# Graph network with experts: residual kept in memory, four gather buffers, no index copies

**Profile.** One profiled execution on the slowest core, in us unless ns is written; L12 is line 12 of the kernel. 1 busy time (PEld: TensorE's weight loads), 2 busy tenths in 40 slices (PEclk: granted clock), 3 DMA queues, 4 the chain that ended last, 5 costly groups with the idle time before them and its releaser, 6 DMA issues.

```text
span 607.7 us, 14517 instructions
## 1 busy us (share of the span) xinstructions
PE 469.6 (77%) x3793; PEld 446.6 (73%) x3794; DVE 443.6 (73%) x1817; ACT 345.6 (57%) x986; POOL 389.3 (64%) x380
## 2 busy tenths in 40 slices
PE   0688989999999798888485899999888888887000
PEld 0577989999899788878485899899777777776000
DVE  3575796999899989887766644444688788788654
ACT  1133436463645344344263567667898999998543
POOL 1875663646364666777777777774477777777670
PEclk9998999999999989997688899999999999999555
DMA  6788786878686835149344465565455655654321
GB/s 200 225 292 279 269 277 240 265 252 261 227 252 237 259 146 187 45 165 339 116 140 122 118 191 156 170 171 155 131 166 151 174 159 164 164 151 124 86 64 41
DMA packets 124096, 111.38 MB, mean 183 GB/s; under 512 B 8049, under 2 KB 110737, under 8 KB 123921
## 3 DMA queue, kind: packets, MB, share of 16 engines
q1 hardware_dynamic: 114112, 93.34, 49.5%
q0 software_dynamic: 8192, 16.79, 9.8%
q10 hardware_dynamic: 1744, 0.69, 0.4%
HBM read 65.18 MB, written 37.75 MB: 169 GB/s over the span
## 4 chain that ended last, share of the span: by engine, by line
PE 28%; DVE 25%; issue 16%; POOL 16%; ACT 8%; DMA 5%; DVEq 1%; POOLq 1%; ACTq 0%; SPq 0%
POOL gath L478 13%; PE AG L519 8%; PE AG L680 6%; PE AG L697 4%; DVE vv L1056 3%; DVE st L999 3%; DMA xhat<-in_x 2%; DVE sm L1047 2%; DMA adj_st<-in_adj 2%; ACT hid L908 2%; PE AG L521 2%; PE TR L666 2%; DVE topi L1115 2%; ACT xn L758 2%; DVE mv L1005 1%
## 5 line engine op out<-in xcount | busy, mean ns | idle before, releaser
L478 POOL DMA_INDIRECT gath<-expert_outputs,idxg x128 | 131.1, 1024 | 49.0 <-issue 35.8
L442 POOL DMA_INDIRECT expert_inputs<-xhat,pos x128 | 125.9, 984 | 41.2 <-issue 38.2
L680 PE MATMUL AG<-pack,hid 128*128 x768 | 123.9, 284 | 14.0 <-DVE ysb L1335 7.1
L680 PEld LDWEIGHTS AG<-pack,hid 128*128 128x128 f32 x768 | 102.5, 194 | 23.2 <-issue 22.7
L519 PE MATMUL AG<-zp,mask_even 128*128 128x258 f32 (+1 forms) x512 | 80.4, 301 | 8.9 <-DVE vv L1056 7.1
L908 ACT ACTIVATE hid<-AG,wc 128x128 f32<-128x128 f32 x216 | 66.1, 365 | 35.1 <-PE AG L697 34.7
L697 PE MATMUL AG<-xsT,wc 128*128 128x128 f32 x432 | 71.4, 290 | 18.5 <-DVE wc L1328 9.6
L519 PE MATMUL AG<-zp,mask_odd 128*128 128x258 f32 (+1 forms) x512 | 79.0, 298 | 6.1 <-DVE vv L1056 4.4
L1335 DVE TENSOR_TENSOR ysb<-AG,pack 128x128 f32<-128x128 f32 x192 | 54.7, 286 | 39.0 <-PE AG L680 37.5
L1328 DVE COPY wc<-pack 128x258 f32 x195 | 59.4, 306 | 27.9 <-issue 17.5
L796 ACT ACTIVATE ee<-vv,neg 128x256 f32<-128x256 f32 x64 | 32.6, 509 | 81.4 <-DVE vv L1056 80.5
(11 more groups left out here) (148 smaller groups left out, 968.1 us busy)
## 6 DMA issues: line engine op xcount, KB each, us to landing
adj_st<-in_adj SPq DMA_DIRECT2D x32, 1024.0 KB, 6.2
expert_inputs<-zero SPq DMA_DIRECT2D x48, 256.0 KB, 8.0
xs<-expert_inputs SPq DMA_DIRECT2D x48, 256.0 KB
expert_outputs<-ysb SPq DMA_DIRECT2D x48, 256.0 KB
xhat<-in_x SPq DMA_DIRECT2D x8, 512.0 KB, 8.1
xhat<-xn SPq DMA_DIRECT2D x8, 512.0 KB, 3.4
out<-h SPq DMA_DIRECT2D x16, 256.0 KB, 2.4
xb<-xhat SPq DMA_DIRECT2D x7, 512.0 KB, 3.4
```

Source lines behind the costliest of these rows:

```text
L442: pool.indirect_dma_start(xs_d[g][:, :], bass.IndirectOffsetOnAxis(ap=pos[:, b, k, t:t + 1], axis=0), xhat2[:, b * T + t, :], None).then_i ...
L478: pool.indirect_dma_start(gath[:, u, t * KSEL + k, :], None, y_d[g][:, :], bass.IndirectOffsetOnAxis(ap=idxg[:, u, k, t:t + 1], axis=0)).t ...
L680: m = nc.tensor.matmul(YB[r % 2][:, 0:H], hid[:, r % 4, half, :], pack[:, bass.ds(e, 1), W2C + half * H:W2C + (half + 1) * H] .rearrange(" ...
```

**Timings so far.**

| what | value |
|---|---|
| median of 3 runs | 611.34 us (608.57 to 615.02) |
| profiled execution | 609.56 us, span in the trace 607.7 us |
| PE / DVE / ACT / POOL busy | 469.6 / 443.6 / 345.6 / 389.3 us |
| chain that ended last, largest shares | PE 28%, DVE 25%, issue 16%, POOL 16% |
| largest line of the chain | POOL gath L478, 13% |
| gathers, L478, 128 of them | 131.1 us busy, 1024 ns each |
| DMA | 111.38 MB, mean 183 GB/s |

**Task.**

```python
# x: 8 x 1024 x 128 f32, adj: 8 x 1024 x 1024 int32; 16 experts, 2 chosen per row
x = x + gnn(layernorm(x), ...)        # two graph convolutions with elu; masks are adj == 1 ...
def ffn(x):                           # x is layernorm of the sum above
    topk_vals, topk_idx = top_k(x @ gate_w + gate_b, 2)
    topk_w = softmax(topk_vals)
    expert_out = relu(x @ w1[e] + b1[e]) @ w2[e] + b2[e]
    y = x + sum(topk_w * expert_out of the two chosen)
    return (y - mean(y)) / sqrt(var(y) + 1e-5) * gamma + beta
x = x + ffn(layernorm(x))             # the x ahead of ffn is "the residual"
```

**Modification.** The residual `x1b` of each batch is stored to memory and loaded again quad by quad into one of two buffers; ScalarE's rebuilding of it, and the statistics kept for that, go. GpSimd gathers with the indices in `pos` where they lie, into four buffers in place of the two; the buffers take the room of `zp`, which the convolutions no longer use then. The loops over octs and quads of the second half are written out.

```diff
+        x1_d = nc.dram_tensor("residual", (P, NT, H), f32).ap()
...
+        with ExitStack() as conv_phase:
+            zp = [... sbuf_tensor(f"zp{c}", [P, T, AGW], f32r) for c in (1, 2)]
+        gath_all = sb("gath", [P, 4, T * AGW // 2])
...
-        uc = xh1[:, QT:2 * QT, :]
+        uc = [xh1[:, QT:2 * QT, :], xb[:, 0:QT, :]]
... SyncE
+            def keep_x1(b):
+                sp.wait_ge(dve_h, pair_no(1, b + 1, PAIRS - 1) + 1)
+                sp.dma_start(x1_d[:, b * T:(b + 1) * T, :], x1b[:]).then_inc(x1_kept, 16)
+            def x1_load(c):
+                wait(sp, dve_out, c - 1)
+                if c < 2:
+                    sp.wait_ge(x1_kept, 16 * NB)
+                sp.dma_start(uc[c % 2], x1_d[:, c * QT:(c + 1) * QT, :]).then_inc(x1_in[c % 2], 16)
...          def step_loads(b, pieces):
                 load_x(b)
                 copy_x(b)
+                if b > 2:
+                    keep_x1(b - 3)
                 for p in range(2):
                     adj_load(b, p)
...              # likewise keep_x1(NB - 3), (NB - 2) ahead of the weights' load, (NB - 1) behind keep
...          def oct_io(...):
                     out_store(o - C0, u)
+                    x1_load(o - C0 + 2)
... GpSimd
+            def gather_quad(c, g):
+                wait(pool, dve_gath, c - 3)
+                for t in range(QT):
+                    n = c * QT + t
+                    for k in range(KSEL):
+                        pool.indirect_dma_start(
+                            gath[c % 4][:, t * KSEL + k, :], None, y_d[g][:, :],
+                            bass.IndirectOffsetOnAxis(ap=pos[:, n // T, k, n % T:n % T + 1], axis=0)
+                        ).then_inc(gathered[c % 4], 16)
...
-                        nc.gpsimd.tensor_copy(idxg[:, u, :, :], pos[...]).then_inc(pool_idx, 1)
-                        pool.wait_ge(pool_idx, n * 2 + u + 1)
... ScalarE, combine(c)
-                wait(act, dve_out, c)
-                for t in range(QT):
-                    nc.scalar.activation(uc[:, t, :], xhat2[...], ACT.Identity, scale=std2[...],
-                                         bias=mean2[...]).then_inc(act_x1c, 1)
... VectorE, elu2 (writes x1b) and combine, part 4
+                wait(dve, x1_kept, (i - 1) * 16)
-                    dve.wait_ge(act_x1c, (c + 1) * QT)
+                    dve.wait_ge(x1_in[u], (c // 2 + 1) * 16)
... PE, ScalarE, VectorE: Fori over octs and quads -> range, e.g.
-            with pe.Fori(EARLY + 1, O0[NG] - 1) as o:
+            for o in range(EARLY + 1, O0[NG] - 1):
                 oct(o)
```

More of the change, by code:

```diff
@@ L68, in gnn_moe_kernel @@
         xhat2 = sb("xhat2", [P, NT, H])
-        mean2 = sb("mean2", [P, NT])
-        std2 = sb("std2", [P, NT])
         gates = sb("gates", [P, NT, KSEL])
@@ L87, in gnn_moe_kernel @@
         yT = sb("yT", [P, N])
-        zp = [sb(f"zp{c}", [P, T, AGW], f32r) for c in (1, 2)]
+        with ExitStack() as conv_phase:
+            zp = [conv_phase.enter_context(nc.sbuf_tensor(f"zp{c}", [P, T, AGW], f32r)) for c in (1, 2)]
+        GATH = T * AGW // 2
+        gath_all = sb("gath", [P, 4, GATH])
+        gath = [gath_all[:, v, 0:QT * KSEL * H].rearrange("p (n d) -> p n d", d=H) for v in range(4)]
         hs = sb("hs", [P, 2, 2, H])
@@ L144, in gnn_moe_kernel @@
         xsT = sb("xsT", [P, 2, QT * P])
-        idxg = sb("idxg", [P, 2, KSEL, QT], i32)
         with ExitStack() as graph_phase:
@@ L157, in gnn_moe_kernel @@
         ysb = sb("ysb", [P, 2, QT, H])
-        gath = sb("gath", [P, 2, QT * KSEL, H])
         stc = sb("stc", [P, QT, 6])
@@ L186, in gnn_moe_kernel @@
         y_out = [sem(f"y_out{u}") for u in range(2)]
-        gathered = [sem(f"gathered{u}") for u in range(2)]
+        gathered = [sem(f"gathered{v}") for v in range(4)]
         o_out = [sem(f"o_out{u}") for u in range(2)]
         pool_const = sem("pool_const")
-        pool_idx = sem("pool_idx")
         dve_const = sem("dve_const")
@@ L204, in gnn_moe_kernel @@
         xh2_kept = sem("xh2_kept")
+        x1_kept = sem("x1_kept")
+        x1_in = [sem(f"x1_in{u}") for u in range(2)]
         pe_gate, dve_m1, pe_rank, dve_rank = sem("pe_gate"), sem("dve_m1"), sem("pe_rank"), sem("dve_rank")
@@ L217, in gnn_moe_kernel @@
         dve_varc, act_lnc, act_rsc = sem("dve_varc"), sem("act_lnc"), sem("act_rsc")
-        dve_rstdc, act_x1c, act_nc = sem("dve_rstdc"), sem("act_x1c"), sem("act_nc")
+        dve_rstdc, act_nc = sem("dve_rstdc"), sem("act_nc")
         act_gated = sem("act_gated")
@@ L323, in _ @@
                 step_loads(b, pieces[(b - 1) * per:b * per])
+            keep_x1(NB - 3)
             keep(NB - 3)
@@ L327, in _ @@
             sp.wait_ge(pool_mask, NB * PAIRS)
+            keep_x1(NB - 2)
             sp.dma_start(pack[:, :, 0:F], w1_d.rearrange("e h f -> h e f")).then_inc(pack_in, 16)
@@ L374, in _ @@
             keep(NB - 1)
+            keep_x1(NB - 1)
             for g in range(NG):
                 start, end = O0[g], O0[g + 1] - 2
[L377 to L383, removed]
+                for o in range(start, end):
+                    if o == C0 - 2:
+                        x1_load(0)
+                        x1_load(1)
+                    oct_io(o, g, o % 2 if o >= C0 else None)
                 if g + 1 < NG:
@@ L387, in _ @@
                     oct_io(end + u, g, u if end >= C0 else None, following=(g + u, g + 1))
-            with sp.Fori(CT // 2, CQ // 2) as c2:
-                for u in range(2):
-                    out_store(c2 * 2 + u, u)
+            for c in range(CT, CQ):
+                out_store(c, c % 2)
+                if c + 2 < CQ:
+                    x1_load(c + 2)
             for u in range(2):
@@ L462, in _ @@
                     pool.wait_ge(y_out[u], 16 * O0[g + 1])
-                def gather_batch(n):
-                    first = isinstance(n, int) and n == 0
+                for n in range(B0[g], B0[g + 1]):
                     for u in range(2):
[L467 to L473, removed]
-                        pool.wait_ge(pool_idx, n * 2 + u + 1)
-                        pool.sem_inc(passed_pool, 1)
-                        for t in range(QT):
[L477 to L486, removed]
+                        gather_quad(n * 2 + u, g)
         @block.tensor
@@ L875, in gated @@
             def gated(c, u):
-                act.wait_ge(gathered[u], (c - u) * (8 * QT * KSEL) + 16 * QT * KSEL)
+                act.wait_ge(gathered[c % 4], (c // 4 + 1) * 16 * QT * KSEL)
                 for n in range(QT * KSEL):
@@ L880, in gated @@
                     gate = gates[:, bass.ds(c * QT + t, 1), k:k + 1].rearrange("p o k -> p (o k)")
-                    m = nc.scalar.activation(gath[:, u, n, :], gath[:, u, n, :], ACT.Copy, scale=gate)
+                    m = nc.scalar.activation(gath[c % 4][:, n, :], gath[c % 4][:, n, :], ACT.Copy, scale=gate)
                 m.then_inc(act_gated, 1)
             def combine(c):
-                wait(act, dve_out, c)
[L887 to L890, removed]
                 rsqrt(mvc[:, :, 1], dve_varc, c + 1, lnc[:], rc0[:], act_lnc, act_rsc)
@@ L928, in _ @@
             nc.scalar.activation(gp[:], gq[:], ACT.Exp).then_inc(act_gp, 1)
[L929 to L942, removed]
+            for o in range(EARLY, O0[NG]):
+                oct(o, last=o == O0[NG] - 1, quad=(o - C0, o % 2) if o >= C0 else None)
+            for c in range(CT, CQ):
+                gated(c, c % 2)
+                combine(c)
+                combine_norm(c)
         @block.vector
@@ L959, in wait @@
                     dve.wait_ge(dve_self, self.base + (self.n if n is None else n))
[L961 to L968, removed]
             me = Self()
@@ L1081, in stats2 @@
                 ln_stats(1, lambda t: x1b[:, t, :], (2 * p, 2 * p + 1))
[L1083 to L1087, removed]
             def make_mask(b, p, parity):
@@ L1228, in step @@
                         low(1, i - 1, p - 1)
-                    if p == 2 and at > 1:
-                        keep_stats(i - 2)
                     if placing is not None and p < GROUPS[placing]:
@@ L1290, in _ @@
             ln_rstd(NB + 3, kinds(NB))
-            keep_stats(NB - 1)
             def routing(s):
@@ L1350, in combine @@
                     wait(dve, dve_out, c)
-                    y2 = gath[:, u, :, :].rearrange("p (t k) d -> p t k d", k=KSEL)
+                    y2 = gath[c % 4].rearrange("p (t k) d -> p t k d", k=KSEL)
                     link(V.tensor_tensor(yc, xhat2[:, bass.ds(c * QT, QT), :], y2[:, :, 0, :], ALU.add))
@@ L1367, in combine @@
                 if part == 4:
-                    dve.wait_ge(act_x1c, (c + 1) * QT)
-                    link(V.tensor_tensor(uc, uc, beta[:].unsqueeze(1).broadcast_to([P, QT, H]), ALU.add))
+                    dve.wait_ge(x1_in[u], (c // 2 + 1) * 16)
+                    link(V.tensor_tensor(uc[u], uc[u], beta[:].unsqueeze(1).broadcast_to([P, QT, H]), ALU.add))
                 if part == 5:
```

(7 more changed lines are left out.)

**Estimate beforehand.** It took ScalarE as fullest engine in octs with a quad, and GpSimd's late gathers in the tail, as bounds: 609.6 - 12 - 8 + 2, about 590 us, 8 in 10 between 578 and 603.

**Outcome.**

| | before | after |
|---|---|---|
| median | 611.45 us (608.25 to 615.02, 10 runs) | 593.43 us (590.77 to 595.82, 10 runs) |
| profiled execution: time, span | 609.56, 607.7 us | 593.62, 591.9 us |
| oct without a quad (mean of 7 periods) | 8.89 us | 8.04 us |
| oct with a quad (mean of 11 periods) | 11.13 us | 10.15 us |
| last expert result added | 561.3 us | 549.5 us |

A forecast was written before the change was run, and what follows sets the result against it.

The forecast's parts named there:

- 12 us from shorter octs with a quad: Twelve octs carrying a quad's combine: ScalarE loses 1.66 us of residual work per quad, octs go from 11.08 to 10.1 us.
- 8 from GpSimd: Tail behind the last expert result: four buffers and no index copies cut some 30 us of gathers to about 23, saving 7 to 9.
- 2 to pay for storing the residual: Residual stores and loads add 8 MB to 111 MB, standing ahead of adjacency loads and expert weights; charged 2 us.
- the loops vanish with no price: Loop ends vanish; set against median runs lying 2 us above the profile, so that 590 us stays.
- when the last store landed, as assumed: Tail: only quads 14 and 15 wait for the last store, two at about 10.5 us plus about 2.5 us for landing.

**Why the time was forecast and the cause was not.**

The main cause: two parts of the change shorten two streams that wait for each other, PE's "octs" (eight expert tiles each) and GpSimd's gathers for the "quads" (four row tiles each, combined from the expert results). Writing PE's loop over octs out takes 0.66 to 0.81 us off every oct; dropping the index copies takes GpSimd's stream of 16 quads of gathers from 183.9 to 174.7 us, by one trace each. With these two (and the other engines' loops written out) the kernel takes 0.9705 of the time before, as with the whole change (0.9702). Each alone in the kernel before gives almost nothing, 0.9982 for PE's octs written out and 0.9933 for the gathers without copies, since the other stream then sets the end; undone in the changed kernel, which took 593.43 us, they cost 7.3 us (the copies, 600.77 us) and 8.9 us (PE's loop, 602.30 us).

- The forecast was 590 us between 578 and 603; 593.43 was measured. The sum, which comes to 591.6, had 12 us from shorter octs with a quad, 8 from GpSimd and 2 to pay for storing the residual. That the total fits is in part luck: the octs without a quad, put at nothing, gave 6.0 us (seven of them, 8.89 to 8.04 us each), and the first half, where at most the 2 us were expected, ended 6.0 us later; the two cancel.
- The step that failed is the first: ScalarE, busy in 10.35 of 11.08 us, was said to make the oct with a quad long, and the four activations of the residual (1.66 us) to give back 1.0 us per oct. The octs with a quad did get 1.0 us shorter (11.13 to 10.15 us), as forecast, but from another cause. With the residual alone put back on ScalarE the octs take 10.20 us on average in place of 10.15 and the kernel 594.58 us; ScalarE is then busy 10.18 of 10.21 us in one of them; without that work it waits instead, 1.4 us per oct, for VectorE's variances. The busy share named the fullest engine and not what made the oct 11 us long. What the step left out is PE's idle time at the head of each pass of its loop, seven times in seven octs without a quad, where ScalarE was busy only 5.99 of 8.77 us. The row was there to be read in the trace before (361 to 425 us; us in total, times, longest):

```profile
PE AG L697 <- ACT hid L908: 4.3, 7, 0.9
```

The forecast let the loops vanish with no price. With PE's loop alone put back into the changed kernel the octs took 8.85 us without and 10.81 us with a quad, and the same idle time was there again (4.0 us in seven octs).

- The Trainium skill, in Perfetto Trace Analysis, section Identifying the Most-Contended Engine, takes the engine with the highest occupancy to be the one to optimize first. In the octs with a quad that was ScalarE (10.35 of 11.08 us), and the measurement differs: with the loops written out, 1.66 us less on it moved the oct by 0.05 us (10.20 to 10.15).
- The Trainium skill, in Runtime: NRT & Kernel Launch, section Instruction fetch mechanics, says that a taken branch to a target outside the two pages of instructions at hand makes the engine wait for a fetch, and gives this as one reason why kernels prefer full unrolling. The runs agree as to the side: 8.85 us per oct with PE's loop, 8.04 without. That fetching is what PE waits for is not shown by any of them.
- GpSimd's 8 us were put on buffers and copies together, in the tail behind the last expert result, and this step missed too. The wait for a buffer at quad 2 (12.21 us) did go, but with the wait of two buffers put back alone the kernel took 595.58 us, 2 us more, within its uncertainty; the copies alone cost 7 us. In the tail only 4.0 us were gained, 46.4 to 42.4, because the two last quads (14 and 15) did not start when the last store landed, as assumed, but when GpSimd was through with quad 13, at 556.85, over 7 us behind the last expert result.
- The price of 2 us for storing and loading the residual is not to be seen: the first half ended 6.0 us later with the change (304.6 against 298.6 us), but as late without any residual in memory (304.2 and 307.5 us in two changed kernels where ScalarE rebuilt it).

Not tried: the two causes without the loops of the other four engines written out. PE's octs alone written out gave 8.31 us per oct without a quad where all loops written out gave 8.04, so that the others' loops seem to have some share; and the gathers without copies in the kernel before had GpSimd's loop written out as well.

**What to carry to other kernels.**

When two streams feed each other, speeding up either alone can show almost nothing (0.9982 and 0.9933 here, 0.9705 together); before a part is discarded for that, look which wait takes over, and change both. Look for a limit in the idle time at the head of each period, in a stretch without the work under suspicion too, rather than in the fullest engine; and check in the kernel's text whether the engine named as ending that idle time had not long been done. And undo the part of a change that its description puts first: here, the residual in memory, it gave nothing clear of the noise.

**What the runs showed of the hardware.**

- One loop on PE costs 0.66 to 0.81 us per pass of an oct, seen as some 0.6 us of idle time ahead of its first matmul of the pass (4.0 us in seven passes). The trace puts it down to ScalarE, but in the one pass followed the last result that PE needs from ScalarE there had been ready for 1.7 us. What PE does in that time is open.
- The mean time of one gather moved between 1011 and 1060 ns over these kernels, with a median of 1014 ns after the whole change and of 944 to 948 ns in all others. The cause is open.
- The first half's last norm started at 302.3 to 307.5 us in the six traces with PE's octs written out and at 298.6 to 300.9 us in the three with PE's loop, though its own code is the same but for the residual's stores. Each is one profiled execution; 4.2 of the 6 us between before and after are there by 62 us, ahead of the first store of the residual at 88 us. The cause is open.
